# A graph layer's gather: two of 28 slots made by TensorE instead of fetched, with another prologue

## The chip, the cores and the metric

One core of one Trainium2 chip. Its engines are named as in the profile: PE (TensorE; PEld are its weight loads), DVE (VectorE), ACT (ScalarE), POOL (GpSimd) and SP (SyncE, which here only issues DMAs). The metric is the time of one execution of the whole kernel on the device, in microseconds (us).

## The reference

There are N = 3125 nodes of C = 256 features and E = 50000 edges, sorted by their target `dst`. Everything is float32.

```python
ln1  = layernorm(x)                                        # no scale, no shift
num  = segment_sum(ln1[src] * edge_weight[:, None], dst)   # for each target node
wsum = maximum(segment_sum(edge_weight, dst), 1e-8)
o    = ln1 @ W_self.T + (num / wsum[:, None]) @ W_neigh.T + gnn_bias
x    = x + o / maximum(norm(o, axis=-1), 1e-12)
h    = layernorm(x)
for _ in range(30):                                        # "the layers"
    h = h + 0.01 * tanh(h);  h = h * sigmoid(h)
    h = layernorm(h) * ln_w + ln_b
    h = h @ W.T + b
out  = x + h
```

## The kernel before

**Prologue.** The nodes are cut into NT = 28 tiles of P = 112 rows (row t*112 + p lies in tile t, partition p), four tiles to a group, seven groups. SP loads x group by group. DVE computes the statistics of a group (`x_stats`, L538), ACT the deviation (L414), DVE the factors (`x_factors`, L549), and ACT writes the normalised rows into `work` (L421); DVE writes those of the last group (L580). SP stores the rows to the scratch tensor `ln1_scratch` in DRAM (L328), from which they will be gathered. Edge tables are 98 rows of 256 entries twice; the second half is loaded as 97 rows and a short tail (`load_edges`, L292). PE transposes these tables, so that one column holds 128 edges. DVE makes the group tables (L519: first target and number of windows of each group of 256 edges), folds the weights and makes their fp16 parts; PE transposes the weights (L813 on) and ACT evicts them (L426). POOL clears `numT`, the transposed sum over edges (L347).

**The gather loop** (L349, L433, L655, L861) has 14 bodies of 14 groups of edges. A group is 256 edges, two slots of 128. POOL fetches for each slot the 128 rows of `ln1_scratch` named by one column of `idx`, by one indirect DMA (L356); slot r of the ring `gath` has 28 places, so a body fills the ring once. For each group DVE makes a weighted one-hot of 64 columns for both slots (`make_onehot`, L634), PE multiplies the fetched rows with it (`window`, L838: four fp32 products, eight instructions), and DVE adds the window to `numT` (`add_window`, L641). Further windows of a group (L667 on, L872 on) did not occur with these inputs: L643 ran 196 times. At every second group DVE copies four columns of `srcT` to `idx` (L681), which lets POOL fetch those slots for the next body (`s_idx`). In between, twice per body, ACT copies a tile of `work` to `row_slot`, PE transposes it, ACT evicts it, and PE multiplies it with W_self (`self_product`, L853); DVE adds the bias into `y_sb` (L646). The one-hot for a group is made one group ahead; PE waits for the slots' fetches (`s_g`) and for the one-hot (`s_oh`). At the turn of a body PE and DVE load the 28 table entries of the next body into registers (L657, L864).

**After the loop.** PE multiplies `numT` tile by tile with W_neigh (L890), DVE divides by the weight sums and adds (L697), then follow residual and statistics, and 30 layers (L915 to L951 on PE), the last product by rows (L931), the result (L766) and the stores.

The order of work is written out by hand on each engine, with semaphores; nothing is planned by a program.

Of the kernel before, what the change touches and what calls it, by code (L numbers as in the profile page):

```python
# [29 lines left out]
F16 = mybir.dt.float16  # L30
I32 = mybir.dt.int32
ALU = mybir.AluOpType
# [4 lines left out]
def gnn_ffn_kernel(nc, x, src, dst, edge_weight, w_self, w_neigh, gnn_bias, ln_w, ln_b, w_ffn, b_ffn, out):  # L37
# [14 lines left out]
    FULL = (NT - 1) * P  # L52
    TAIL = N - FULL
    TAIL_A = 96
# [14 lines left out]
    assert GROUPS % RG == 0 and RING % SEG == 0 and 1 << W_SHIFT == W and TAIL_A < TAIL <= P and NT == 2 * BODIES  # L69
# [3 lines left out]
    with ExitStack() as ctx:  # L73
# [15 lines left out]
        iota_f = sb("iota_f", [128, SPAN])  # L89

# [66 lines left out]
        psS = ps[:, 6, 0:128]  # L157

# [4 lines left out]
        s_x = [sem(f"x_loaded_{g}") for g in range(NG)]  # L163
        s_par = sem("parameters_loaded")
# [24 lines left out]
        s_go = sem("gathers_go")  # L189
        s_win = sem("window_product")  # L190
# [14 lines left out]
        s_sd = sem("deviation_ready")  # L205
# [32 lines left out]
        LEAD = 2  # L238
        BIAS_AT = (2, 3, 4, 5, K_LAST - 5, K_LAST - 3, K_LAST - 1)

# [3 lines left out]
        def move_rows(eng, dram, tile, g, s, store):  # L244

            def move(d, t):
                if store:
                    eng.dma_start(d, t).then_inc(s, 16)
                else:
                    eng.dma_start(t, d).then_inc(s, 16)  # L250

            full = dram[0:FULL, :].rearrange("(t p) c -> p t c", p=P)
            if g < NG - 1:
                move(full[:, rows_of(g), :], tile[:, rows_of(g), :])
            else:
                move(full[:, g * GT:NT - 1, :], tile[:, g * GT:NT - 1, :])
                move(dram[FULL:FULL + TAIL_A, :], tile[0:TAIL_A, NT - 1, :])
                move(dram[FULL + TAIL_A:N, :], tile[TAIL_A:TAIL, NT - 1, :])

# [29 lines left out]
        RUNS = [(0, BODIES, 2)]  # L289
        TRANSPOSE_AT, PRODUCT_AT, SUM_AT = (2, 9), (4, 11), (5, 12)  # L290

        def load_edges(eng, table, tile, s):  # L292
# [5 lines left out]
            eng.dma_start(tile[0:RQ - 1, 1, :], rest).then_inc(s, 16)  # L298
# [8 lines left out]
        def _(sp):  # L307
            for g in range(NG):
                if g == NG - 1:
                    sp.wait_ge(s_touch, 2)  # L310
                move_rows(sp, x, x_sb, g, s_x[g], False)
            load_edges(sp, dst, small_i, s_dst)
            fill_edges(sp, dst, small_i, s_dst)
            for m, w in enumerate((w_self, w_neigh, w_ffn)):
                sp.dma_start(w_raw[:, m, :, :], w.rearrange("(k p) c -> p k c", p=128)).then_inc(s_par, 16)
# [6 lines left out]
            ln1_out = ln1_dram.rearrange("(t p) c -> p t c", p=P)  # L322
# [677 lines left out]
```

## Time and profile before

| | us |
|---|---|
| median of 3 runs | 1402.97 (1401.31 to 1405.85) |
| profiled execution | 1404.68 |
| span of its trace | 1402.9 |
| PE busy | 1230.4 |
| DVE busy | 960.2 |
| POOL busy | 1100.1 |
| ACT busy | 757.8 |

How to read it: the span goes from the first to the last instruction of the trace. Busy times are those of one engine, and engines run beside each other. PE's is no measure of how well it is used, since its instructions overlap and the clock changes: the granted clock is a mean over a stretch of two levels, 1.2 and 2.4 GHz, given as a share of the upper one. In the rows, "[0.30 <-issue]" is idle time of the engine before the instruction and what ended it; "issue" means that it waited for nothing that the profile shows. A merged row ("x16") runs from the first one's start to the last one's end, so it holds the last one's own length; the next may start before that.

### The profile page before, as it was taken

The page shows a single profiled execution, that of the slowest core. Times are in us where ns is not written, and L with a number is a line of the kernel's source. Part 1 is how long each engine was busy: PE and PEld are TensorE (multiplying, and loading weights), DVE is VectorE, ACT ScalarE, POOL GpSimd, SP SyncE. Part 2 cuts the span into 40 slices and gives each one's busy share as a digit, 9 for nine tenths or more (in the row PEclk, how much of TensorE's full clock was granted, in tenths as well). Part 3 has the DMA queues.
Part 4 walks back from the last instruction along what each step waited for, and adds up shares of the span by engine and source line. Part 5 has one row for each costly group of instructions (what it writes and reads, how often), then busy time and mean ns, then how long its engine had stood idle before and what let it go on. Part 6 is the DMA issues. An engine that isn't in the chain of part 4 may idle for free.

```text
span 1402.9 us, 35012 instructions
## 1 busy us (share of the span) xinstructions
PE 1230.4 (88%) x12112; PEld 889.5 (63%) x12113; DVE 960.2 (68%) x1849; ACT 757.8 (54%) x1438; POOL 1100.1 (78%) x1271
## 2 busy tenths in 40 slices
PE   0688877788778787589999999999999999999997
PEld 0678777777777676456666666666666666666657
DVE  6544333333333335878888888888888888888886
ACT  4100000000000002778888888888888888888882
POOL 2677777777777773488888888888888888888896
PEclk9955555555555558789999999999999999999999
DMA  7433333333333330000000000000000000000003
GB/s 190 125 106 106 106 106 106 106 106 106 106 106 106 106 106 24 1 2 3 0 0 0 0 0 0 0 0 0 0 0 0 0 0 0 0 0 0 0 1 92
DMA packets 31072, 63.65 MB, mean 45 GB/s; under 512 B 7343, under 2 KB 18436, under 8 KB 30980
## 3 DMA queue, kind: packets, MB, share of 16 engines
q0 software_dynamic: 18816, 51.41, 12.7%
q1 hardware_dynamic: 11738, 10.96, 2.8%
q14 instruction: 77, 0.63, 0.1%
q10 hardware_dynamic: 426, 0.40, 0.1%
q8 instruction: 15, 0.25, 0.1%
HBM read 56.33 MB, written 6.41 MB: 45 GB/s over the span
## 4 chain that ended last, share of the span: by engine, by line
PE 65%; POOL 16%; issue 8%; DVE 6%; DMA 2%; DVEq 1%; ACT 0%; ACTq 0%; POOLq 0%
PE ps L915 32%; POOL gath L356 14%; PE ps L947 13%; PE ps L788 9%; PE ps L843 7%; PE ps L857 2%; DMA gath<-ln_scratch,idx 1%; PE ps L931 1%; DMA src_i<-in_src_dram 1%; DVEq L657 1%; DVE x_sb L704 1%; POOL x_sb L375 1%; DVE y_sb L697 1%; POOL rstep L386 1%; DVE st L708 1%
## 5 line engine op out<-in xcount | busy, mean ns | idle before, releaser
L356 POOL DMA_INDIRECT gath<-ln_scratch,idx x392 | 371.3, 947 | 150.9 <-issue 141.8
L843 PE MATMUL ps<-onehot,gath 128*128 128x64 f32 x1568 | 337.7, 399 | 95.2 <-DVE onehot L637 61.7
L843 PEld LDWEIGHTS ps<-onehot,gath 128*128 128x128 f32 x1568 | 326.4, 310 | 116.6 <-DVE onehot L637 79.3
L391 POOL TENSOR_TENSOR gath<-work,iota_f 128x896 f16<-128x896 f32 x210 | 398.6, 1899 | 0.6 <-DVE iota_f L759 0.6
L915 PE MATMUL ps<-iota_f,w 128*128 128x448 f16 x1624 | 375.1, 354 | 0.0
L464 ACT ACTIVATE gath<-ps,bcol 128x448 f32<-128x448 f32 x406 | 254.1, 626 | 97.0 <-PE ps L915 97.0
L439 ACT COPY lnT<-ps 128x224 f32<-128x224 f32 x28 | 9.7, 346 | 458.0 <-PE ps L788 458.0
L474 ACT ACTIVATE numT<-gath,bcol 128x448 f32<-128x448 f32 x406 | 246.5, 656 | 0.0
L915 PEld LDWEIGHTS ps<-iota_f,w 128*128 128x128 f16 x1624 | 159.3, 98 | 114.4 <-issue 1.3
L756 DVE TENSOR_TENSOR work<-numT,ps 128x896 f32<-128x896 f32 x210 | 225.0, 1072 | 3.1 <-PE ps L788 3.1
L386 POOL TENSOR_TENSOR rstep<-vstep,mhalf 128x4 f32<-128x4 f32 x210 | 211.5, 1007 | 18.7 <-POOL vstep L383 4.4
L759 DVE TENSOR_TENSOR iota_f<-numT,ps 128x896 f16<-128x896 f32 x210 | 225.7, 1075 | 0.0
L737 DVE TENSOR_TENSOR gath<-ps,gath 128x896 f32<-128x896 f32 x210 | 221.1, 1053 | 2.5 <-ACT gath L464 2.5
L915 PE MATMUL ps<-gath,w 128*128 128x448 f16 x812 | 220.7, 354 | 0.0
L482 ACT ACTIVATE gath<-numT 128x896 f32<-128x896 f32 x210 | 199.4, 950 | 2.0 <-issue 0.3
L643 DVE TENSOR_TENSOR numT<-numT,ps 128x128 f32 x196 | 56.4, 288 | 191.6 <-PE ps L843 191.1
L637 DVE TENSOR_SCALAR onehot<-iota_f,dstT,wT 128x64 f32<-128x64 f32 x394 | 108.5, 331 | 80.7 <-issue 69.4
L788 PE MATMUL ps<-ident,rstep 128*128 128x128 f32 x840 | 137.5, 287 | 6.4 <-POOL rstep L386 6.3
L752 DVE STREAM_TRANSPOSE stats<-ps 128x128 f32<-128x128 f32 x210 | 66.5, 317 | 106.0 <-PE ps L947 106.0
L947 PE MATMUL ps<-numT,ones_c 128*32 128x112 f32 x3360 | 125.2, 267 | 8.6 <-ACT gath L482 8.5
L947 PEld LDWEIGHTS ps<-numT,ones_c 128*32 128x32 f32 x3360 | 74.0, 109 | 85.7 <-issue 80.8
L915 PEld LDWEIGHTS ps<-gath,w 128*128 128x128 f16 x812 | 79.7, 98 | 74.7 <-issue 0.9
(119 smaller groups left out, 906.9 us busy)
## 6 DMA issues: line engine op xcount, KB each, us to landing
gath<-ln_scratch,idx POOLq DMA_INDIRECT x392, 2.7
ln_scratch<-work SPq DMA_DIRECT2D x7, 448.0 KB, 5.8
x_sb<-in_x_dram SPq DMA_DIRECT2D x6, 448.0 KB, 11.4
out_dram<-x_sb SPq DMA_DIRECT2D x6, 448.0 KB
x_sb<-in_x_dram SPq DMA_DIRECT2D x1, 336.0 KB
out_dram<-x_sb SPq DMA_DIRECT2D x1, 336.0 KB
w_raw<-in_L_gnn_W_self_dram SPq DMA_DIRECT2D x1, 256.0 KB, 3.1
w_raw<-in_L_gnn_W_neigh_dram SPq DMA_DIRECT2D x1, 256.0 KB, 3.5
```

Of the source, the lines that this page charges most:

```text
L356: nc.gpsimd.indirect_dma_start(out=gath[:, r, :], out_offset=None, in_=ln1_dram[:, :], in_offset=bass.IndirectOffsetOnAxis(ap=idx[:, r:r + ...
L386: nc.gpsimd.tensor_tensor(rstep[:, r, :], vstep[:, r, :], mhalf[:, :], ALU.pow).then_inc(s_rs, 1)
L391: nc.gpsimd.tensor_tensor(loT[:, g, :, :], hnT[:, g, :, :], hiT[:, g, :, :], ALU.subtract).then_inc(s_lo, 1)
L464: nc.scalar.activation(uT[:, i % 2, c, :], psZ[:, (i % 2) * KC + c, 0:B], ACT.Tanh, bias=zero_col[:, 0:1] if first else bcol[:, c:c + 1], ...
L474: nc.scalar.activation(sT[:, (i - 1) % NG, c, :], uT[:, (i - 1) % 2, c, :], ACT.Silu, bias=zero_col[:, 0:1] if first else bcol[:, c:c + 1] ...
L737: nc.vector.tensor_tensor(uT[:, i % 2, :, :], psZ[:, (i % 2) * KC:(i % 2 + 1) * KC, 0:B], uT[:, i % 2, :, :], ALU.add).then_inc(s_u, 1)
L756: nc.vector.tensor_tensor(strips(hnT[:, g, :, :]), strips(sT[:, g, :, :]), factors(r), ALU.mult).then_inc(s_hn, 1)
L759: nc.vector.tensor_tensor(strips(hiT[:, g, :, :]), strips(sT[:, g, :, :]), factors(r), ALU.mult).then_inc(s_hi, 1)
L788: return nc.tensor.transpose(o, i, ident[0:n, 0:n])
L843: mm = nc.tensor.matmul(psB[:, j % 2, c * W:(c + 1) * W], rows, onehot[:, j % 2, h, :], start=(h == 0), stop=(h == 1))
L915: mm = nc.tensor.matmul(psZ[:, (i % 2) * KC + d, 0:B], w16[:, wp, c, d * 128:(d + 1) * 128], (loT if part else hiT)[:, g, c, :], start=(n ...
L947: mm = nc.tensor.matmul(o, ones_c[:, row, :], nodes[:, j, :, :], start=(n == 0), stop=(n == len(parts) - 1), tile_position=(0, 32 * j))
```

## The change

Rows are laid out anew: partition p holds the 28 consecutive rows p*28 to p*28+27, so that a load or store moves 4 KB pieces; 111 partitions are full (PB), the last one has 17 rows. Loads are split at partition 96 (PA) between SP and ACT. The edge tables' 97 rows go as 96 and 1; edge weights move from ACT's queue to SP's. POOL makes the factors of the first normalisation with pow, one group after the other, instead of ACT and DVE; ACT normalises five groups (NA) and DVE two. The normalised rows go to `y_sb` instead of `work`. ACT clears `numT`. `work` is used for two fp16 parts of the normalised rows, high (ACT) and low (DVE).

In the loop, slots 4 and 18 are no longer fetched (but for slot 4 of the first body). For each of them PE sums 28 pairs of one-hot products over all 28 tiles: the one-hot (node number equals source number) is the stationary operand, the fp16 high and low parts are the moving one. The 28 tiles are cut into 7 chunks of 4 (`dense_chunk`); one chunk stands behind each window, those for slot 18 in the first seven groups of the body that uses it, those for slot 4 in the last seven of the body before. For each chunk DVE makes a one-hot of 4 x 128 columns (`dense_onehot`) from `ps_src`, the 128 source numbers spread over the partitions, which PE writes once per slot (`spread_sources`). ACT copies a finished slot into the ring (`dense_rows`). The last body stands as a loop of its own, since it makes only slot 18.

```diff
+        parts = work_all[:, :, :].rearrange("p t c -> p (t c)").bitcast(F16).rearrange("p (m t c) -> p m t c", m=2, t=NT)
+        hot = sb("hot", [P, 2, GT, 128], F16)
+        node_id = sb("node_id", [P, NT])
+        srcF = sb("srcF", [128, 2, BODIES])
+        src_col = sb("src_col", [128, 2])
...
+        psD = ps[:, 7, :].rearrange("p (a c) -> p a c", a=2)
...
+        DENSE = (4, 18)
+        HALF = RG // 2
...
-            eng.dma_start(tile[0:RQ - 1, 1, :], rest).then_inc(s, 16)
+            eng.dma_start(tile[0:PA, 1, :], rest[0:PA, :]).then_inc(s, 16)
+            eng.dma_start(tile[PA:RQ - 1, 1, :], rest[PA:RQ - 1, :]).then_inc(s, 16)
...
-                if g == NG - 1:
-                    sp.wait_ge(s_touch, 2)
-                move_rows(sp, x, x_sb, g, s_x[g], False)
+                sp.dma_start(x_sb[0:PA, rows_of(g), :], row_blocks(x)[0:PA, rows_of(g), :]).then_inc(s_x[g], 16)
             load_edges(sp, dst, small_i, s_dst)
             fill_edges(sp, dst, small_i, s_dst)
+            sp.wait_ge(s_dve, 1)
+            load_edges(sp, edge_weight, rows_w, s_wts)
...
-            ln1_out = ln1_dram.rearrange("(t p) c -> p t c", p=P)
+            ln1_out = ln1_dram.rearrange("(p t) c -> p t c", t=NT)
             for g in range(NG):
-                if g < NG - 1:
+                if g < NA:
                     sp.wait_ge(s_ln1, (g + 1) * GT)
                 else:
-                    sp.wait_ge(s_ln1v, GT)
-                sp.dma_start(ln1_out[:, rows_of(g), :], work[:, rows_of(g), :]).then_inc(s_ln1w, 16)
+                    sp.wait_ge(s_ln1v, (g - NA + 1) * GT)
+                sp.dma_start(ln1_out[:, rows_of(g), :], y_sb[:, rows_of(g), :]).then_inc(s_ln1w, 16)
...
+                sp.dma_start(row_blocks(out)[0:PA, rows_of(g), :], x_sb[0:PA, rows_of(g), :]).then_inc(s_out, 16)
+                sp.dma_start(row_blocks(out)[PA:PB, rows_of(g), :], x_sb[PA:PB, rows_of(g), :]).then_inc(s_out, 16)
+                if g == LASTG:
+                    sp.dma_start(last_partition(out), x_sb[PB:P, 0:REST, :]).then_inc(s_out, 16)
...
-            nc.gpsimd.memset(numT[:], 0.0).then_inc(s_num, 1)
+            pool.wait_ge(s_cst, 3)
+            for g in range(NG):
+                rows = rows_of(g)
+                pool.wait_ge(s_var, g + 1)
+                nc.gpsimd.tensor_tensor(rstd[:, rows], var[:, rows], mhalf[0:P, :], ALU.pow).then_inc(s_rec0, 1)
+                pool.wait_ge(s_rec0, 2 * g + 1)
+                nc.gpsimd.tensor_tensor(sd[:, rows], mv[:, rows, 0], rstd[:, rows], ALU.mult).then_inc(s_rec0, 1)
+                pool.wait_ge(s_rec0, 2 * g + 2)
+                nc.gpsimd.tensor_scalar(shift[:, rows], sd[:, rows], -1.0, SHIFT, ALU.mult, ALU.add).then_inc(s_rec, 1)
 
             pool.wait_ge(s_ln1w, 16 * NG)
+            def gather(r, signal):
+                nc.gpsimd.indirect_dma_start(
+                    out=gath[:, r, :], out_offset=None, in_=ln1_dram[:, :],
+                    in_offset=bass.IndirectOffsetOnAxis(ap=idx[:, r:r + 1], axis=0)).then_inc(signal, 16)
+            pool.wait_ge(s_idx, DENSE[0] // SEG + 1)
+            gather(DENSE[0], s_g[DENSE[0]])
             with pool.Fori(0, BODIES) as i:
                 for seg in range(SEGS):
 
                     pool.wait_ge(s_idx, i * SEGS + (seg + 1))
                     pool.sem_inc(s_go, 1)
                     for r in range(seg * SEG, (seg + 1) * SEG):
-                        nc.gpsimd.indirect_dma_start(
-                            out=gath[:, r, :], out_offset=None, in_=ln1_dram[:, :],
-                            in_offset=bass.IndirectOffsetOnAxis(ap=idx[:, r:r + 1], axis=0)).then_inc(s_g[r], 16)
+                        if r not in DENSE:
+                            gather(r, s_g[r])
...
-            load_edges(act, src, src_i, s_src)
-            fill_edges(act, src, src_i, s_src)
-            act.wait_ge(s_dve, 1)
-            load_edges(act, edge_weight, rows_w, s_wts)
-            def deviation(g):
-                act.wait_ge(s_var, g + 1)
-                nc.scalar.activation(sd[:, rows_of(g)], var[:, rows_of(g)], ACT.Sqrt).then_inc(s_sd, 1)
-            deviation(0)
-            for g in range(NG - 1):
-                deviation(g + 1)
-                act.wait_ge(s_rec, 3 * g + 3)
+            act.dma_start(x_sb[PB:P, 0:REST, :], last_partition(x)).then_inc(s_xe, 16)
+            for g in range(NG):
+                if g == LASTG:
+                    load_edges(act, src, src_i, s_src)
+                    fill_edges(act, src, src_i, s_src)
+                    act.wait_ge(s_touch, 2)
+                act.dma_start(x_sb[PA:PB, rows_of(g), :], row_blocks(x)[PA:PB, rows_of(g), :]).then_inc(s_x[g], 16)
+            for g in range(NA):
+                act.wait_ge(s_rec, g + 1)
                 for t in range(g * GT, (g + 1) * GT):
-                    nc.scalar.activation(work[:, t, :], x_sb[:, t, :], ACT.Identity, bias=shift[:, t:t + 1],
+                    nc.scalar.activation(y_sb[:, t, :], x_sb[:, t, :], ACT.Identity, bias=shift[:, t:t + 1],
                                          scale=rstd[:, t:t + 1]).then_inc(s_ln1, 1)
+            act.wait_ge(s_pad, 1)
+            nc.scalar.copy(numT[:, :, :].rearrange("p k n -> p (k n)"),
+                           zero_col[:, 0:1].broadcast_to([128, KC * SPAN])).then_inc(s_num, 1)
+            for g in range(NG):
+                if g >= NA:
+                    act.wait_ge(s_ln1v, (g - NA + 1) * GT)
+                else:
+                    act.wait_ge(s_ln1, (g + 1) * GT)
+                nc.scalar.copy(parts[0:P, 0, rows_of(g), :], y_sb[:, rows_of(g), :]).then_inc(s_high1, 1)
...
+            def dense_rows(a, i, chunks, signal):
+                act.wait_ge(s_dense, i * RG + (chunks + 1))
+                nc.scalar.copy(gath[:, DENSE[a], :], psD[:, a, :]).then_inc(signal, 1)
+            act.wait_ge(s_ln1v, (NG - NA) * GT)
+            act.wait_ge(s_srcF, 2)
+            act.wait_ge(s_g[DENSE[0]], 16)
+            act.sem_inc(s_dA, 1)
+            for first, end, tiles in RUNS:
                 with act.Fori(first, end) as i:
+                    if end < BODIES:
+                        nc.scalar.copy(src_col[:, :], srcF[:, :, bass.ds(i + 1, 1)].rearrange("p a i -> p (a i)")).then_inc(s_col, 1)
                     for u in range(tiles):
-                        nc.scalar.copy(row_slot[:, u, :], work[:, bass.ds(i * 2 + u, 1), :].rearrange("p a c -> p (a c)")).then_inc(s_row, 1)
+                        nc.scalar.copy(row_slot[:, u, :], y_sb[:, bass.ds(i * 2 + u, 1), :].rearrange("p a c -> p (a c)")).then_inc(s_row, 1)
                         act.wait_ge(s_xT, i * 2 + (u + 1))
                         nc.scalar.copy(lnT[:, u, :, :], psA[:, u, 0:KC * P].rearrange("p (k n) -> p k n", k=KC)).then_inc(s_xTe, 1)
+                        if u == 0:
+                            dense_rows(1, i, HALF, s_dB)
+                    if end < BODIES:
+                        dense_rows(0, i, RG, s_dA)
...
+                if g >= NA:
+                    dve.wait_ge(s_rec, g + 1)
+                    for t in range(g * GT, (g + 1) * GT):
+                        nc.vector.tensor_scalar(y_sb[:, t, :], x_sb[:, t, :], rstd[:, t:t + 1], shift[:, t:t + 1],
+                                                ALU.mult, ALU.add).then_inc(s_ln1v, 1)
...
+                    for a in range(2):
+                        nc.vector.tensor_copy(srcF[:, a, :], psA[:, 0, 0:GROUPS].rearrange("p (i j) -> p j i", j=RG)[:, DENSE[a] // 2, :]).then_inc(s_srcF, 1)
+                if g == 5:
                     dve.wait_ge(s_idxE, 3)
...
+            def dense_onehot(n, c):
+                nc.vector.tensor_tensor(hot[:, c, :, :], ps_src.unsqueeze(1).broadcast_to([P, GT, 128]),
+                                        node_id[:, rows_of(n)].unsqueeze(2).broadcast_to([P, GT, 128]),
+                                        ALU.is_equal).then_inc(s_hot, 1)
+            for g in range(NG):
+                dve.wait_ge(s_high1, g + 1)
+                nc.vector.tensor_tensor(parts[0:P, 1, rows_of(g), :], y_sb[:, rows_of(g), :], parts[0:P, 0, rows_of(g), :],
+                                        ALU.subtract).then_inc(s_low1, 1)
             dve.wait_ge(s_pad, 6)
             dve.wait_ge(s_cst, 3)
             make_onehot(onehot[:, 0, :, :], 0, None, s_oh)
+            dve.wait_ge(s_node, 1)
+            dve.wait_ge(s_sbc, 1)
+            dense_onehot(0, 0)
...
+                        if end < BODIES or j + 1 < HALF:
+                            if (j + 1) % HALF == 0:
+                                dve.wait_ge(s_sbc, i * 2 + (j + 1) // HALF + 1)
+                            dve.wait_ge(s_dense, g + 1)
+                            dense_onehot((j + 1) % HALF, (j + 1) % 2)
...
+            def spread_sources(column):
+                transpose(ps_src, column.broadcast_to([128, P]), 128).then_inc(s_sbc, 1)
+            def dense_chunk(a, j):
+                n = j % HALF
+                for t in range(GT):
+                    for m in range(2):
+                        mm = nc.tensor.matmul(psD[:, a, :], hot[:, j % 2, t, :], parts[0:P, m, n * GT + t, :],
+                                              start=(n == 0 and t == 0 and m == 0), stop=(n == HALF - 1 and t == GT - 1 and m == 1))
+                mm.then_inc(s_dense, 1)
+            pe.wait_ge(s_srcF, 2)
+            spread_sources(srcF[:, 1, 0:1])
+            pe.sem_inc(s_dense, 1)
...
+                            if 2 * j + h in DENSE:
+                                pe.wait_ge((s_dA, s_dB)[DENSE.index(2 * j + h)], i + 1)
+                            else:
+                                pe.wait_ge(s_g[2 * j + h], i * 16 + 16)
...
+                        if end < BODIES or j < HALF:
+                            pe.wait_ge(s_hot, g + 1)
+                            if end < BODIES and j % HALF == HALF - 1:
+                                a = 1 if j >= HALF else 0
+                                pe.wait_ge(s_col, i + 1)
+                                spread_sources(src_col[:, a:a + 1])
+                            if j < HALF:
+                                pe.wait_ge(s_low1, j + 1)
+                            if j % HALF == 0:
+                                pe.wait_ge(s_dB if j else s_dA, i + 1)
+                            dense_chunk(1 if j < HALF else 0, j)
...
+            num_tile = numT[:, :, 0:NT * P].rearrange("p k (n t) -> p k t n", t=NT)
```

## Rows read from the trace of the kernel before

**Rows 1.** The page's slices of the span: POOL's busy tenths, TensorE's granted clock in tenths.
```profile
POOL 2677777777777773488888888888888888888896
...
PEclk9955555555555558789999999999999999999999
```
**Rows 2.** Costliest groups of the page, the gather's line: busy us, mean ns, idle before.
```profile
L356 POOL DMA_INDIRECT gath<-ln_scratch,idx x392 | 371.3, 947 | 150.9 <-issue 141.8
```
**Rows 3.** Timeline around the turn of a body: start us, us, engine, line, operation, [idle before].
```profile
115.62 0.53 DVE L637 TENSOR_SCALAR onehot<-iota_f,dstT,wT 128x64 f32<-128x64 f32 x2
...
116.17 0.29 DVE L643 TENSOR_TENSOR numT<-numT,ps 128x128 f32 x1
116.57 0.17 DVE L681 COPY idx<-srcT 128x4 int32 x1
...
120.69 0.94 POOL L356 DMA_INDIRECT gath<-ln_scratch,idx  x1 [0.30 <-issue]
...
121.96 0.54 DVE L637 TENSOR_SCALAR onehot<-iota_f,dstT,wT 128x64 f32<-128x64 f32 x2 [5.22 <-issue]
```
**Rows 4.** Timeline of the prologue.
```profile
5.46 1.41 DVE L542 BATCH_NORM_STATS2 st<-x_sb 112x6 f32<-112x256 f32 x4 [3.04 <-DMA x_sb<-in_x_dram]
...
17.06 0.18 DVE L553 RECIPROCAL rstd<-sd 112x4 f32<-112x4 f32 x1 [6.60 <-ACT sd L414]
...
26.53 1.40 DVE L542 BATCH_NORM_STATS2 st<-x_sb 112x6 f32<-112x256 f32 x4
...
28.93 1.39 DVE L542 BATCH_NORM_STATS2 st<-x_sb 112x6 f32<-112x256 f32 x4
...
31.94 1.38 DVE L580 TENSOR_SCALAR work<-x_sb,rstd,shift 112x256 f32<-112x256 f32 x4
...
33.24 0.42 DVE L522 CAST rows_d<-small_i 98x512 f32<-98x512 int32 x1
...
41.56 1.22 POOL L356 DMA_INDIRECT gath<-ln_scratch,idx  x1 [31.84 <-issue]
...
49.31 0.75 DVE L618 TENSOR_TENSOR w<-wT_all,w 128x512 f16<-128x512 f32 x1
...
55.19 5.38 PE L843 MATMUL ps<-onehot,gath 128*128 128x64 f32 x24 [3.02 <-issue]
```
**Rows 5.** Chain that ended last, in order of time: start us, us, what.
```profile
536.72 5.40 PE ps L890 x16
...
1387.99 10.49 PE ps L931 x96
```
**Rows 6.** Timeline of PE, a self product and windows at either level of the clock.
```profile
180.55 1.99 PE L857 MATMUL ps<-wT_all,lnT 128*112 128x256 f32 x4
...
183.72 1.10 PE L843 MATMUL ps<-onehot,gath 128*128 128x64 f32 x8 [0.24 <-DMA gath<-ln_scratch,idx]
187.08 1.97 PE L843 MATMUL ps<-onehot,gath 128*128 128x64 f32 x8 [2.26 <-DMA gath<-ln_scratch,idx]
```
**Rows 7.** Timeline of PE, two windows and the operation behind them.
```profile
88.73 3.68 PE L843 MATMUL ps<-onehot,gath 128*128 128x64 f32 x16 [4.45 <-DVE onehot L637]
92.20 0.58 PE L788 MATMUL ps<-ident,row_slot 112*128 112x112 f32 x2
```
**Rows 8.** Stretches: length, busy of PE, PEld, DVE, ACT, POOL, granted clock, DMA share, GB/s.
```profile
180.00:184.00 4.00, 3.76 (x19) 3.19 (x18) 1.26 (x5) 0.00 (x0) 3.09 (x4) 0.67 0.39 109
...
188.00:192.00 4.00, 1.66 (x8) 1.47 (x9) 1.06 (x5) 0.00 (x0) 2.83 (x3) 0.50 0.36 101
```
**Rows 9.** Timeline of DVE at the end of the kernel, two operations of 896 elements.
```profile
1380.87 1.09 DVE L756 TENSOR_TENSOR work<-numT,ps 128x896 f32<-128x896 f32 x1 [0.30 <-PE ps L788]
1381.87 1.08 DVE L759 TENSOR_TENSOR iota_f<-numT,ps 128x896 f16<-128x896 f32 x1
```
**Rows 10.** Timeline of PE at the entry of the layers, dense fp16 products.
```profile
608.20 1.70 PE L915 MATMUL ps<-iota_f,w 128*128 128x448 f16 x4
...
614.18 0.92 PE L915 MATMUL ps<-iota_f,w 128*128 128x448 f16 x4
```

More of the change, by code:

```diff
@@ L51, in gnn_ffn_kernel @@
     B = GT * P
-    FULL = (NT - 1) * P
-    TAIL = N - FULL
-    TAIL_A = 96
+    PA = 96
+    PB = N // NT
+    REST = N - PB * NT
     W = 64
@@ L68, in gnn_ffn_kernel @@
     assert GT == 4 and NG == 7 and SPAN >= N + W and SPAN >= NT * P and NT == NG * GT and C == 256 and 0 < LAST <= EG
[L69 removed]
+    assert GROUPS % RG == 0 and RING % SEG == 0 and 1 << W_SHIFT == W and PA < PB == P - 1 and NT == 2 * BODIES
     ln1_dram = nc.dram_tensor("ln1_scratch", [NT * P, C], F32, kind="Internal").ap()
@@ L189, in gnn_ffn_kernel @@
         s_go = sem("gathers_go")
+        s_node = sem("node_numbers_made")
+        s_srcF = sem("dense_sources_kept")
+        s_high1 = sem("ln1_high_parts")
+        s_low1 = sem("ln1_low_parts")
+        s_col = sem("dense_source_columns_ready")
+        s_sbc = sem("dense_sources_spread")
+        s_hot = sem("dense_onehot_ready")
+        s_dense = sem("dense_chunk_product")
+        s_dA = sem("dense_first_slot_filled")
+        s_dB = sem("dense_second_slot_filled")
         s_win = sem("window_product")
@@ L238, in gnn_ffn_kernel, with row_blocks, last_partition @@
         LEAD = 2
+        NA = 5
         BIAS_AT = (2, 3, 4, 5, K_LAST - 5, K_LAST - 3, K_LAST - 1)
+        LASTG = (REST - 1) // GT
         def rows_of(g):
             return slice(g * GT, (g + 1) * GT)
[L244 to L252, printed above, removed]
-            if g < NG - 1:
[L254 to L258, printed above, removed]
+        def row_blocks(dram):
+            return dram[0:PB * NT, :].rearrange("(p t) c -> p t c", t=NT)
+        def last_partition(dram):
+            return dram[PB * NT:N, :].rearrange("(a t) c -> a t c", a=1)
         def ffn_slots(slot, eng, layer_step=None):
@@ L547, in x_stats @@
                 nc.vector.tensor_scalar(var[:, rows_of(g)], mv[:, rows_of(g), 1], LN_EPS, None, ALU.add).then_inc(s_var, 1)
-            def x_factors(g):
-                rows = rows_of(g)
-                dve.wait_ge(s_sd, g + 1)
-                nc.vector.reciprocal(rstd[:, rows], sd[:, rows]).then_inc(s_rec, 1)
-                dve.wait_ge(s_rec, 3 * g + 1)
-                nc.vector.tensor_tensor(sd[:, rows], mv[:, rows, 0], rstd[:, rows], ALU.mult).then_inc(s_rec, 1)
-                dve.wait_ge(s_rec, 3 * g + 2)
-                nc.vector.tensor_scalar(shift[:, rows], sd[:, rows], -1.0, SHIFT, ALU.mult, ALU.add).then_inc(s_rec, 1)
             per = GROUPS * 2
@@ L577, in _ @@
                         nc.vector.tensor_copy(idx[:, a:a + SEG], srcT[:, a:a + SEG]).then_inc(s_idx, 1)
-            dve.wait_ge(s_rec, 3 * NG)
-            for t in range(NT - GT, NT):
-                nc.vector.tensor_scalar(work[:, t, :], x_sb[:, t, :], rstd[:, t:t + 1], shift[:, t:t + 1],
-                                        ALU.mult, ALU.add).then_inc(s_ln1v, 1)
             group_tables()
@@ L889, in _ @@
                 for k in range(KC):
-                    mm = nc.tensor.matmul(psN[0:P, t % ZB, 0:C + 1], numT[:, k, t * P:(t + 1) * P], neighT[:, k, :],
+                    mm = nc.tensor.matmul(psN[0:P, t % ZB, 0:C + 1], num_tile[:, k, t, :], neighT[:, k, :],
                                           start=(k == 0), stop=(k == KC - 1))
```

33 lines of the change are left out of this document (16 added, 17 removed).

## The prediction

> **What bounds the kernel now.** I read the slices of the page first. Left to right there are three stages: a prologue of one slice and a half, a gather stage in which POOL stands at 7 and TensorE's granted clock at 5 tenths, and from slice 15 the layers, where the clock goes to 9 [rows 1]. The change touches the first two. In the gather stage a full POOL digit would be the sign of a bound, and 7 is not full; so the next view is the group of the gather's line. It has 392 fetches of 0.947 us busy, and the idle time in front of them is nearly all "issue" [rows 2]. One fetch starts 1.25 us after the other, with 0.30 us between them that nothing fills (the POOL line) [rows 3]. 392 x 1.25 = 490 us, from the first at 41.56 [rows 4] to about 532; the layer product after the loop starts at 536.72 [rows 5]. So POOL's issue pace sets this stage: 28 x 1.25 = 35.1 us per body, 14 bodies.
>
> PE is no idle partner, though. At the lower level of its clock (1.2 of 2.4 GHz) eight window products read 1.97 us, the last one's way out included [rows 6], and sixteen of them are followed by the next operation after 92.20 - 88.73 = 3.47 us [rows 7], so a window occupies PE for 1.73. With 14 windows, two self products of some 1.8 (1.99 read [rows 6]) and their transposes of 0.35, PE is busy for some 29 of 35 us. At full clock a window reads 1.10 [rows 6]; less the same way out (1.97 - 1.73 = 0.24) it occupies 0.86.
>
> DVE has a pause at the turn of every body: its last one-hot before the turn starts at 115.62, its add at 116.17, its index copy at 116.57, and then nothing until 121.96, 5.22 us of "issue" [rows 3]. PE, which needs that one-hot for its second window, has to wait in it too.
>
> **The prologue.** DVE sits 6.60 us until ACT delivers the first deviation [rows 4]; ACT issues eight DMAs before it computes anything. The change takes deviations off ACT (POOL makes the factors with pow), and loads 97 rows as 96 and 1. The stall goes; what is late next is DVE's own row of statistics. Statistics start at 5.46 when the first x lands; with factors a group took 28.93 - 26.53 = 2.40 [rows 4], of which the three factor operations leave; I take 2.0 (estimate; 2.4 is the upper end, 1.4, the statistics alone, the lower). 7 x 2.0 = 14.0, plus the source casts and copies (about 1.5), two groups normalised on DVE at 1.38 (L580) and 0.6 of index copies: group tables start at 5.5 + 14.0 + 1.5 + 2.8 + 0.6 = 24.4, before at 33.24 [rows 4]. The last ln1 store leaves at about 24 and POOL's first fetch moves from 41.56 to about 30.
>
> That fetch no longer decides. From group tables to the first window pass 55.19 - 33.24 = 21.95 us [rows 4], DVE's tables, weight folds and loop entry, all unchanged, and the change appends seven low parts of 1024 elements and a first dense one-hot. The nearest row for a low part is L618, the same operation on 512 elements, 0.75 [rows 4]; on long tiles DVE starts operations of 896 elements 1.00 us after one another [rows 9], so 1.13 for 1024, 7 x 1.13 = 7.9, bounds 7.0 and 10.5. 24.4 + 21.95 + 7.9 = 54.3. That is when window 1 can start, for which DVE must be in its loop; window 0 needs only what lies before the entry and starts some 2.5 earlier. Before, window 0 started at 55.19 and window 1 1.7 later. So 11 us won on POOL become 2.6 on the path. ACT's new work (zeroing numT, seven high parts; 12 us by estimate, behind five normalised groups that end near 19) lies beside DVE's tables and folds, which last until about 44; uncovered, it would delay the low parts. SP's queue gets the five pieces of edge weights ahead of the parameters (2 us by estimate); DVE wants parameters only 6 us behind its tables, at 30, and SP has issued all of them before 20, since it waits for nothing in front of them any more.
>
> **The loop.** POOL loses 2 fetches in each body and makes one ahead: 365 x 1.25 = 457 us instead of 490, 32.6 per body. In exchange PE gets 14 dense chunks per body (8 products, 256 columns, fp16), DVE 14 dense one-hots (512 elements from PSUM), ACT two copies of 256 elements, and PE two one-column transposes.
>
> A chunk's price is in the trace: L931 has the same moving shape, 96 products in 10.49 us at full clock [rows 5], 0.109 each, 0.87 per chunk. At the lower level it is twice that, 1.75: four products of L915 read 1.70 there against 0.92 at full clock [rows 10], way out included in both. One dense one-hot: 512/896 of 1.00 plus the fixed part gives 0.60; L618 alone reads 0.75, and half of 0.60 would be a lower end. I take 0.60, the pace of the nearest long rows.
>
> Now the chain of one body with PE at full clock, from window 1 to window 1 of the next body. PE: 13 windows x 0.86 + 12 chunks x 0.87 + self products and transposes 2.1 (half of twice 1.8 and 0.35) + two spreads 0.1 = 23.8. Then, behind window 13: add 0.40 (116.57 - 116.17 [rows 3]) with 0.25 to see the signal, one-hot 0.60, index copy 0.17, the pause 5.05 behind it, next one-hot 0.55 (116.17 - 115.62) = 7.0. Sum 30.8, under POOL's 32.6. In this stretch DVE needs 0.55 + 0.40 + 0.60 + an index copy every second time = 1.65 per group against PE's 1.73: about level, so any slip of DVE shows.
>
> **PE's clock.** What the rows show: in the loop the granted clock rose only right behind a self product (L857), 14 times of 28 (one is the product at 180.55 [rows 6]), and was at 0.50 again some four us later (0.67 in 180 to 184, 0.50 in 188 to 192 [rows 8]); it never lived through a turn. At the entry of the layer stack PE idled, ran dense fp16 products at the lower level from 608.20 until about 613, and has stayed at full clock from there on [rows 1, 10]. The dense chunks are such products, so I expect the clock to rise in every body and to fall in the 4 to 5 us in which PE has little to do at the turn. About 5 us of dense work at the lower level is one group and a half (1.73 + 1.75 each); with windows between them I take two. A group at the lower level costs 0.87 + 0.88 = 1.75 more than at full clock, but DVE's 1.65 is hidden in it; two cost 3.5: 34.3 per body. The Trainium skill ("TensorE: Matmul & The Clock Gate", Part 1) says that the half clock is the default, that sustained activity releases it and idling takes it back; that speaks against adding work to PE in a loop with such a turn, and the trace agrees on both (0.50 at the turn [rows 8], the slices of 9 from the layers on [rows 1]).
>
> End of the loop: window 1 at 54.3, thirteen bodies x 34.3 = 446, a last body with only six more chunks (13 x 0.86 + 6 x 0.87 + 2.1 + 3.5 = 22.0), and 2.4 (estimate: add, sum, add) from the last window to the layer product: 524.7. Before: 536.7 [rows 5]. Gain 12.0.
>
> **Behind the loop** nothing is on the path: weights read from numT with a stride (PE has 1 to 2 us of slack per group there, DVE sets the pace), stores in 4 KB pieces with one or two issues more. 0, bounds -1 and +3.
>
> Against the profiled execution's own 1404.68 (span 1402.9 and 1.8 around it), 1.7 above the median of the runs: 1404.7 - 12.0 = 1392.7. I say 1392.
>
> **Rivals.**
> 1. *The clock lives through the turns.* For: in the layer product stage it stayed at 1.00 over pauses of 1.7 us. Against: it fell at each turn of the loop so far. Then the chain is 30.8 and POOL bounds: 30 + 457 = 487, plus the 4.8 from its last fetch (41.56 + 371.3 + 150.9 - 31.8 of first wait = 532.0 [rows 2, 4]) to the layer product: 492; a few waits for indices add up to 10. Time 1360 to 1370, say 1366.
> 2. *DVE becomes the bound (slower).* Place: the one-hot between add and index copy. Its iteration is 1.65 by my price; up to 1.73 it is hidden behind PE. If the operation reads 0.75 and the new waits cost 0.1, it is 1.90: 0.17 x 12 groups x 13.5 bodies = 28 on top of 1392: 1420. It decides from an iteration of 1.80 on (12.0 / 162 groups = 0.07 over 1.73). For: pauses of half a us by "issue" are strewn over DVE's loop already. Against: operations of 896 elements follow each other without a gap [rows 9].
> 3. *The clock rises late (slower).* If window and chunk in turn don't raise it and only the self product at the fifth group does, behind which it stays up, 4.5 groups are slow: 30.8 + 7.9 = 38.7 per body, 54.3 + 13 x 38.7 + 26 + 2 = 585: 1453. If it never rises, a body takes some 55 and the time is past 1650. For: the whole gather stage, with PE busy for 29 of 35 us, stood at 5 tenths [rows 1]. Against: it did rise behind half of the self products.
> 4. *Nothing won:* PE waits for the two copied slots (s_dA, s_dB), which ACT fills late because it is held by its transposes. A slot has two groups' time or more between its last chunk and its window; it would cost 1 us per body: 1405.
>
> **How the numbers follow.** Forecast 0.42, rivals 0.20, 0.18, 0.16 (0.04 of it never), 0.04. A measurement of this kernel tells 0.3% from no change, 4.2 us: under 1398.8 is faster, over 1407.2 slower. The forecast's spread (10 us to either side, for the turn and the number of slow groups) puts 0.36 under, 0.06 within; rival 1 is under; rival 2 starts at break-even: 0.04 within, 0.14 slower; rival 3 slower; rival 4 0.03 within, 0.01 slower. Faster 0.56, same 0.13, slower 0.31. The range reaches from rival 1's lower end, 1358, to past rival 2, 1425; rival 3 is left out. The forecast's own range is 1382 to 1402.
>
> **What would show it.** Right: POOL's first fetch near 30 and the first window near 52; slices with PEclk at 7 to 8 in the loop; the clock at 0.50 behind each turn for two groups; POOL with waits for index copies (bodies of 34 us, not 32.6); L890 at 524. Wrong: a clock of 0.5 all along (rival 3), DVE without gaps and PE waiting for the dense one-hot (rival 2), bodies of 32.6 with POOL waiting for nothing (rival 1).

## The result, and the profile after

The changed kernel takes 1428.32 us (median of four runs, 1423.96 to 1432.42) against 1402.43 for the kernel before in the same session: ratio 1.0185, 95% interval 1.016 to 1.021. It is slower by 26 us. The forecast was 1392, and the range up to 1425 missed the median by 3 us.

The profiled execution took 1432.42, its span is 1430.6. The page's slices, POOL's busy tenths and the granted clock, and POOL's group among the costliest:

```profile
POOL 4776666666666663468888888888888888888886
...
PEclk9987777777777779969999999999999999999999
...
L379 POOL DMA_INDIRECT gath<-ln_scratch,idx x365 | 350.2, 959 | 175.8 <-issue 96.0
```

POOL fell from 7 to 6 in the gather stage, although the clock rose from 5 to 7 [rows 1]. It issues 27 fetches fewer and yet stands idle longer in front of them, 175.8 us against 150.9 [rows 2]. The waits of the loop's steady part (95 to 540 us; columns: us in total, times, longest) say for what. Apart from its own issue pace, POOL waits for DVE's index copies, which come once per two groups, and DVE waits for PE's windows. So PE sets the pace.

```profile
POOL gath L379 <- DVE idx L749: 73.3, 48, 3.8
```
```profile
DVE numT L691 <- PE ps L911: 137.2, 132, 2.5
```

The layer product, first thing behind the loop, by its line (min/median/max ns, first and last start):

```profile
L988 PE MATMUL ps<-neighT,numT x112: 377/379/573, 565.8 to 600.5; 128*112 128x257 f32 x112
```

It starts 29.1 us later than before [rows 5]; from there to the end it is 1430.6 - 565.8 = 864.8 us, before 1402.9 - 536.7 = 866.2. All of the loss is ahead of it, and the prologue isn't the place, as its timeline shows (start us, us, engine, line, operation, [idle before and what ended it]):

```profile
6.27 1.41 DVE L600 BATCH_NORM_STATS2 st<-x_sb 112x6 f32<-112x256 f32 x4 [0.98 <-DMA x_sb<-in_x_dram]
...
16.89 1.41 DVE L600 BATCH_NORM_STATS2 st<-x_sb 112x6 f32<-112x256 f32 x4 [2.83 <-DMA x_sb<-in_x_dram]
...
26.98 0.42 DVE L578 CAST rows_d<-small_i 98x512 f32<-98x512 int32 x1
...
31.20 1.21 POOL L379 DMA_INDIRECT gath<-ln_scratch,idx  x1 [5.56 <-DMA ln_scratch<-y_sb]
...
46.29 8.03 DVE L708 TENSOR_TENSOR work<-y_sb,work 112x1024 f16<-112x1024 f32 x7
...
54.83 1.97 PE L911 MATMUL ps<-onehot,gath 128*128 128x64 f32 x8 [8.20 <-DVE onehot L685]
```

POOL starts 10 us earlier than before [rows 4], the first window (54.83) 0.4 earlier. What remains is the loop, and there every body has the same picture. PE's timeline at one turn, and the clock in stretches of 4 us (length, PE's busy time, granted clock, DMA share, GB/s):

```profile
243.21 1.10 PE L911 MATMUL ps<-onehot,gath 128*128 128x64 f32 x8 [1.57 <-issue]
244.14 1.42 PE L937 MATMUL ps<-work,hot 112*128 112x256 f16 x8
247.13 1.97 PE L911 MATMUL ps<-onehot,gath 128*128 128x64 f32 x8 [1.57 <-DVE onehot L685]
248.89 1.91 PE L937 MATMUL ps<-work,hot 112*128 112x256 f16 x8
250.60 1.81 PE L911 MATMUL ps<-onehot,gath 128*128 128x64 f32 x8
252.20 1.92 PE L937 MATMUL ps<-work,hot 112*128 112x256 f16 x8
253.91 0.58 PE L856 MATMUL ps<-ident,row_slot 112*128 112x112 f32 x2
...
259.21 1.91 PE L937 MATMUL ps<-work,hot 112*128 112x256 f16 x8
260.92 1.43 PE L925 MATMUL ps<-wT_all,lnT 128*112 128x256 f32 x4
262.19 1.00 PE L911 MATMUL ps<-onehot,gath 128*128 128x64 f32 x8
263.02 1.04 PE L937 MATMUL ps<-work,hot 112*128 112x256 f16 x8
263.90 1.00 PE L911 MATMUL ps<-onehot,gath 128*128 128x64 f32 x8
```
```profile
240.00:244.00 4.00, 2.42 (x21) 1.00 0.36 106
244.00:248.00 4.00, 2.43 (x15) 0.58 0.34 100
248.00:252.00 4.00, 4.00 (x22) 0.50 0.37 103
...
256.00:260.00 4.00, 4.00 (x21) 0.50 0.19 57
260.00:264.00 4.00, 4.00 (x28) 0.78 0.30 91
264.00:268.00 4.00, 4.00 (x40) 1.00 0.13 35
```

The clock falls to 0.50 inside chunk 0 of the new body. From window 1 on PE has no gap, windows (L911) and chunks (L937) follow one another, and yet they run at half clock for four groups, until the first self product (L925); behind it the clock is at 1.00 to the next turn. A group at half clock takes 253.91 - 250.60 = 3.31 us (where the next operation starts), one at full clock 263.90 - 262.19 = 1.71. This is so at all 12 turns within the loop of thirteen bodies, and the clock is at half for 17.1 us behind each. The turn into the last body, which is a loop of its own, has one pause of 1.22 us on PE (ahead of 543.30), and the clock doesn't fall there. The first one-hot behind DVE's pause comes at 95.87, 133.56, 171.30 and so on to 509.42: 37.60 us per body, where 34.3 was forecast.

### The profile page after: what moved, and what is told of

Read it like the earlier page. It is cut to its first block, busy times and chain, and to the rows that moved or that the text cites. A ratio compares the mean times of both kernels' runs of the same rounds, so it can differ in the third digit from the quotient of the medians.

```text
span 1430.6 us, 38662 instructions
## 1 busy us (share of the span) xinstructions
PE 1313.5 (92%) x13651; PEld 953.4 (67%) x13652; DVE 1070.1 (75%) x2030; ACT 777.5 (54%) x1475; POOL 1083.6 (76%) x1265
## 4 chain that ended last, share of the span: by engine, by line
PE 84%; DVE 6%; issue 4%; POOL 2%; DVEq 2%; DMA 1%; ACT 0%; ACTq 0%; POOLq 0%
PE ps L1013 31%; PE ps L937 13%; PE ps L911 13%; PE ps L1045 13%; PE ps L856 9%; PE ps L925 2%; DVEq L719 2%; PE ps L1029 1%; DMA x_sb<-in_x_dram 1%; DVE x_sb L772 1%; DVE y_sb L765 1%; POOL x_sb L409 1%; POOL rstep L420 1%; DVE onehot L685 1%; DVE st L776 1%
## 5 line engine op out<-in xcount | busy, mean ns | idle before, releaser
L379 POOL DMA_INDIRECT gath<-ln_scratch,idx x365 | 350.2, 959 | 175.8 <-issue 96.0
L911 PE MATMUL ps<-onehot,gath 128*128 128x64 f32 x1568 | 243.2, 309 | 47.7 <-DVE onehot L685 27.6
L911 PEld LDWEIGHTS ps<-onehot,gath 128*128 128x128 f32 x1568 | 237.6, 230 | 62.0 <-DVE onehot L685 32.7
L937 PE MATMUL ps<-work,hot 112*128 112x256 f16 x1512 | 247.1, 318 | 0.0
L937 PEld LDWEIGHTS ps<-work,hot 112*128 112x128 f16 x1512 | 176.7, 121 | 31.0
L478 ACT COPY gath<-ps 128x256 f32<-128x256 f32 x27 | 10.0, 372 | 251.6 <-PE ps L937 251.6
L856 PE MATMUL ps<-ident,rstep 128*128 128x128 f32 x840 | 137.5, 286 | 8.0 <-POOL rstep L420 7.9
L702 DVE TENSOR_TENSOR hot<-ps,node_id 112x512 f16<-112x512 f32 x189 | 130.6, 691 | 8.6 <-PE ps L937 4.8
```

The source lines that it names most:

```text
L379: nc.gpsimd.indirect_dma_start(out=gath[:, r, :], out_offset=None, in_=ln1_dram[:, :], in_offset=bass.IndirectOffsetOnAxis(ap=idx[:, r:r + ...
L856: return nc.tensor.transpose(o, i, ident[0:n, 0:n])
L911: mm = nc.tensor.matmul(psB[:, j % 2, c * W:(c + 1) * W], rows, onehot[:, j % 2, h, :], start=(h == 0), stop=(h == 1))
L937: mm = nc.tensor.matmul(psD[:, a, :], hot[:, j % 2, t, :], parts[0:P, m, n * GT + t, :], start=(n == 0 and t == 0 and m == 0), stop=(n == ...
```

## The experiments

The theory: the time went to groups that run at 1.2 GHz behind each turn until a self product raises the clock, in a chain that the chunks made PE's. Rivals: DVE's added one-hots bound the loop; the pause at the turn is itself the cost; the new prologue costs time. Ratios are against the kernel before; runs e1 to e4 and e5 to e8 each shared a session. The last two columns are from the profiled execution: mean from turn to turn, and mean stretch at half clock behind a turn where that was steady. The profiled execution of the change is the slowest of its four, that of e6 the fastest.

| run | median us | 95% of the ratio | layer product at | body | half clock |
|---|---|---|---|---|---|
| the change | 1428.32 | 1.016 to 1.021 | 565.8 | 37.60 | 17.1 |
| e1 prologue alone | 1392.78 | 0.989 to 0.995 | 526.8 | 34.64 | nearly all |
| e2 128 rows | 1361.96 | 0.968 to 0.972 | 495.9 | 31.31 | |
| e3 self product early | 1397.12 | 0.993 to 0.997 | 530.6 | 35.06 | 11.2 |
| e4 turn filled | 1361.46 | 0.967 to 0.972 | 496.4 | 31.23 | 0 |
| e5 128 made, 112 used | 1426.64 | 1.014 to 1.021 | 559.6 | 36.92 | |
| e6 self product late | 1472.14 | 1.047 to 1.051 | 601.1 | 39.86 | 21.4 |
| e7 filled before the turn | 1373.04 | 0.972 to 0.986 | 509.4 | 32.45 | |
| e8 128 rows and filled | 1363.82 | 0.970 to 0.974 | 495.5 | 31.18 | |

**e1: the prologue alone.** The loop is that of before: 28 fetches per body.

```diff
-                        if r not in DENSE:
-                            gather(r, s_g[r])
+                        gather(r, s_g[r])
...
-                            dense_chunk(1 if j < HALF else 0, j)
```

> The reordered prologue alone: all 28 slots are fetched by POOL, no high and low parts, no one-hot products. Theory (the time went to groups that run at 1.2 GHz behind each turn of the body, in a chain that the dense chunks made PE's): without chunks POOL's issue pace is the bound again, 31.2 + 392 x 1.25 + 4.8 = 526 for the layer product (565.8 with the change, 536.7 before), 1392 to 1396 in all. Rival (the new prologue, its stores or its row order cost time in or behind the loop): 1405 or more.

Measured 1392.78, the layer product at 526.8. The reordered prologue is no loss but a gain of 12 us, as long as POOL sets the pace. So the loss lies in what the change does in the loop.

**e2: the same chunks over 128 partitions.** The sources are spread and the one-hots made over 128 partitions too, and ACT zeroes partitions 96 to 127 of the parts before it writes the high ones.

```diff
-        hot = sb("hot", [P, 2, GT, 128], F16)
+        hot = sb("hot", [128, 2, GT, 128], F16)
...
-                        mm = nc.tensor.matmul(psD[:, a, :], hot[:, j % 2, t, :], parts[0:P, m, n * GT + t, :],
+                        mm = nc.tensor.matmul(psD[:, a, :], hot[:, j % 2, t, :], parts[:, m, n * GT + t, :],
...
+            nc.scalar.copy(work_all[96:128, :, :].rearrange("p t c -> p (t c)"),
+                           zero_col[96:128, 0:1].broadcast_to([32, NT * C])).then_inc(s_zero, 1)
```

> The whole change, with the dense chunks contracted over 128 partitions rather than 112 (the last 16 are zeros; ACT zeroes 32 partitions of the parts in the prologue, some 6 us, beside DVE's tables). Same count and shape of instructions. If the place at which the clock rises depends only on the self product, nothing moves: 1428, body 37.6 us. If the chunks come to raise it by themselves, behind group 1 or 2 of the body, two to three groups of 1.58 us are won in each of 13 bodies: 1365 to 1390. If DVE's one-hot bounds (rival), no change or slower by 128/112 of nothing: 1428.

1361.96, 66 us below the change and better than the best case that was expected. The timeline of PE at the start of the loop:

```profile
56.18 1.97 PE L915 MATMUL ps<-onehot,gath 128*128 128x64 f32 x8 [8.20 <-DVE onehot L689]
57.94 1.92 PE L941 MATMUL ps<-work,hot 128*128 128x256 f16 x8
59.65 1.38 PE L915 MATMUL ps<-onehot,gath 128*128 128x64 f32 x8
60.87 1.04 PE L941 MATMUL ps<-work,hot 128*128 128x256 f16 x8
```

The first chunk takes 1.92, the second 1.04: the clock rises within the second window, 7 us before the first self product (67.09). At the first turn it falls and is back behind the second group (half clock from 88 to 95); then it stays at 1.00 through eight turns, with PE's pauses of some 1.6 us still there, and falls for 3.4 us at two of the three that follow (371 and 436). DVE's work is the same as in the change, and it kept up with bodies of 30.7 us (turns at 122.44, 153.16, 183.83), so DVE was not the bound.

**e3 and e6: the self product earlier and later.** One line each (the comments name the run): the transposes of a body's first tile, its self product and its sum change place together; nothing is added or removed.

```diff
-        TRANSPOSE_AT, PRODUCT_AT, SUM_AT = (2, 9), (4, 11), (5, 12)
+        TRANSPOSE_AT, PRODUCT_AT, SUM_AT = (1, 9), (2, 11), (3, 12)      # e3
+        TRANSPOSE_AT, PRODUCT_AT, SUM_AT = (4, 9), (6, 11), (7, 12)      # e6
```

> The whole change, with the first self product of a body at its third group rather than its fifth (transposes at the second). Nothing is added or removed. Theory (clock rises only behind the self product): it rises two groups earlier, 2 x 1.58 = 3.2 us per body in 13 bodies = 41 us: 1387, body 34.4 us. Rivals (DVE's one-hot is the bound; the pause at the turn itself is the cost): the order of PE's work is nothing to them, 1428.

> The whole change, with the first self product of a body at its seventh group rather than its fifth (transposes at the fifth, sum at the eighth). Theory (the clock rises behind the self product and nothing else in a body): two more groups at half clock, 2 x 1.58 = 3.2 us per body, in 13 bodies 41 us: body 40.8, 1469. If window and chunk in turn raise the clock by themselves a little later, it rises before the product and the time is between 1428 and 1445. If the product's place doesn't matter (rivals): 1428.

1397.12 and 1472.14: moving one tile's transposes and product moves the time by 75 us, which no rival allows. The median of e6 is as expected (1469), while at the layer product of the profiled executions the loss is 601.1 - 565.8 = 35.3 us; e3 won 31 us rather than 41. In e3 the rise doesn't always come in the product itself, as here, where one more window runs at half clock behind it:

```profile
134.03 1.92 PE L925 MATMUL ps<-wT_all,lnT 128*112 128x256 f32 x4
135.74 1.81 PE L911 MATMUL ps<-onehot,gath 128*128 128x64 f32 x8
137.34 1.21 PE L937 MATMUL ps<-work,hot 112*128 112x256 f16 x8
138.38 1.00 PE L911 MATMUL ps<-onehot,gath 128*128 128x64 f32 x8
```

And in e6 the clock rose in 4 of the 11 bodies from turn to turn ahead of the product, in the window behind the tile's transposes (L856, float32 too):

```profile
152.16 1.92 PE L937 MATMUL ps<-work,hot 112*128 112x256 f16 x8
153.87 0.58 PE L856 MATMUL ps<-ident,row_slot 112*128 112x112 f32 x2
154.24 1.55 PE L911 MATMUL ps<-onehot,gath 128*128 128x64 f32 x8
155.63 1.04 PE L937 MATMUL ps<-work,hot 112*128 112x256 f16 x8
...
158.33 1.03 PE L925 MATMUL ps<-wT_all,lnT 128*112 128x256 f32 x4
```

So "the self product and nothing else" was too narrow: it is the tile's transposes and product. The transposes alone don't always do it: in the change two more groups ran at half clock behind them at all 12 turns (253.91, above). Ahead of both, windows and 112-row chunks raised the clock at no turn of the three kernels, over four groups in e6. The dose agrees: above the 30.7 us of a body at full clock, e3, the change and e6 lose 4.4, 6.9 and 9.2 us per body with 11.2, 17.1 and 21.4 us at half clock, 0.39, 0.40 and 0.43 per us.

**e4, e7, e8: the turn filled.** Needless fp16 products of 512 columns over 128 rows; nothing reads their result. The cut shows e4; e7 has the eight behind chunk 13 alone (j == RG - 1), and e8 is e2 with the lines of e4.

```diff
+            def fill(n):
+                for _ in range(n):
+                    nc.tensor.matmul(psA[:, 1, :], w16[:, 0, 0, 0:128], w16[:, 0, :, :].rearrange("p k c -> p (k c)"),
+                                     start=True, stop=True)
...
                             dense_chunk(1 if j < HALF else 0, j)
+                        if end < BODIES and j in (0, RG - 1):
+                            fill(8 if j == 0 else 8)
```

> The whole change, with 16 needless fp16 products of 512 columns per body on PE, 8 behind chunk 13 and 8 behind chunk 0, where PE waits at the turn (some 1.7 us each eight at full clock). Their result is used by nothing. Theory: the clock stays at 1.00 through the turn, no group runs at half clock, POOL bounds with 32.6 us per body: 54.8 + 13 x 32.6 + 22 + 2.4 = 503 for the layer product, 1366 to 1372. Rival (the turn's pause costs, not the clock): PE's added work lengthens the turn by up to 3.5 us per body, 1428 to 1470.

1361.46, under the 1366 to 1372 that were expected. The turn, in PE's timeline (L944 are the needless products):

```profile
239.52 1.89 PE L944 MATMUL ps<-w 128*128 128x512 f16 x8
241.32 1.10 PE L911 MATMUL ps<-onehot,gath 128*128 128x64 f32 x8
242.25 1.04 PE L937 MATMUL ps<-work,hot 112*128 112x256 f16 x8
243.13 1.89 PE L944 MATMUL ps<-w 128*128 128x512 f16 x8
245.27 1.11 PE L911 MATMUL ps<-onehot,gath 128*128 128x64 f32 x8 [0.25 <-DVE onehot L685]
```

Two pauses of 1.6 us are now one of 0.25. The clock stayed at 1.00 through all turns and fell at 484 us, in the last body behind its last chunk; 47 us of useless products (13 x 3.6) won 67. The pause of DVE is as long as ever, so the turn itself is not the cost. Whether the clock stays up because the pauses are filled or because products over 128 rows were added, this run doesn't tell: in its first body the clock rose within the first eight of them.

```profile
58.47 3.05 PE L944 MATMUL ps<-w 128*128 128x512 f16 x8
61.36 1.00 PE L911 MATMUL ps<-onehot,gath 128*128 128x64 f32 x8
```

> The needless products behind chunk 13 alone, 8 per body; none behind chunk 0. Tells which of PE's two pauses at the turn (1.6 us in front of window 0, 1.6 us and more in front of window 1) takes the clock. If the fall needs both pauses together: the clock stays up and the time is near 1361. If the second pause alone takes it: it falls behind chunk 0 as with no filling, body 37.6, 1428.

Neither: 1373.04, with runs from 1366 to 1386. The clock fell at the first three turns, then lived through eight in a row (bodies of 30.7 us), and fell at the next: at the last in the pause in front of window 1 (452), at the first three within 2 us behind the start of that window (97, 134, 172). With half the filling the fall is no longer the rule.

**e5: what made 128 rows different.** e2 but for one line: everything is made over 128 partitions, and the products read 112.

```diff
-                        mm = nc.tensor.matmul(psD[:, a, :], hot[:, j % 2, t, :], parts[:, m, n * GT + t, :],
+                        mm = nc.tensor.matmul(psD[:, a, :], hot[0:P, j % 2, t, :], parts[0:P, m, n * GT + t, :],
```

> All that the run with 128 rows has (the sources spread and the one-hots made over 128 partitions, the zeroed rows, ACT's extra copy), but the chunk products read 112 of the partitions again. Open is what kept the clock up there: the chunks' 128 rows, or another moment of the turns that the extra copy brought with it. If it is the rows: the clock falls at each turn again and rises behind the first self product, body 37.6 us, 1428. If it was the moment of the turns: 1362 again.

1426.64, the change's time again, with the fall at each of the 12 turns. The rise came at 10 of them with the self product and at 2 behind the tile's transposes, after 10.2 us at half clock. The products' rows made the difference, not the extra copy or the moment.

> 128 rows and the 16 needless products together. Both alone came to POOL's issue pace (layer product at 495.9 and 496.4 us), so nothing should be left to win: 1358 to 1363, with the clock at 1.00 from the first body to the last turn. If groups at half clock still cost anything in the run with 128 rows (its clock fell at four turns), up to 3 us less.

1363.82, just over the 1358 to 1363 that were expected. Nothing is left to win together, since POOL bounds: the last bodies of e4 take 32.5 us (turns at 337.46 and 434.97, three bodies), where 26 fetches at 1.25 make 32.5. The version to keep is e2, 3.0% (2.8 to 3.2) under the kernel before and 4.6% under the change (1361.96 / 1428.32, medians of two sessions), without needless products.

## Why the prediction was wrong

The forecast was a gain of 12 us, and the kernel lost 26; the prediction gave 0.31 to slower and 0.56 to faster. The forecast and the profiled execution differ by 1432.4 - 1392.7 = 39.7 us: 41.1 at the layer product (565.8 against 524.7), less 1.4 behind it.

- **The step that failed is "two groups at the lower clock".** It rested on the layers' entry, where about 5 us of dense fp16 products raised the clock [rows 10], and took the chunks for "such products". Those products contract 128 rows, the chunks 112; e2 against e5 shows that this decides here. Measured are 6.9 us per body (37.6 less 30.7), as much as 4.3 groups at 1.60 (3.31 - 1.71), in place of 3.5, two groups at 1.75. From window 1 of the first body to that of the last it makes 58.3 to 544.5, 486.2 us, where thirteen bodies of 34.3 are 446: +40.3. The rows also said that every rise of the loop before came right behind a self product; that was the better guide, and rival 3 was built on it. Rival 3 came true in kind; its 38.7 per body was 1.1 high, 1453 was 25 high, and it had 0.16, of which 0.04 was for a clock that never rises.
- **The body at full clock was right.** 30.8 was worked out for the chain, and e2 and e7 show 30.7. Some of that is luck: the pause behind the index copy is 5.22 by [rows 3], where the sum has 5.05, and it measures 4.3 to 4.9 in these runs, while the dense one-hot was taken too short (below). POOL's floor of 32.6 shows as 32.5 at the end of e4. In e2 rival 1 is the kernel that runs: 1366 forecast, 1362 measured; bodies come faster than POOL's 32.6 at first because it has fetched ahead since 30 us.
- **Rival 2 fell.** The dense one-hot reads 0.69, above the 0.60 taken; it lies in the wait for PE, and in e2 DVE with the same work carries bodies of 30.7. Its group on the page of the change:

```profile
L702 DVE TENSOR_TENSOR hot<-ps,node_id 112x512 f16<-112x512 f32 x189 | 130.6, 691 | 8.6 <-PE ps L937 4.8
```

- **The prologue:** low parts 8.03 for 7.9, POOL's start 31.2 for 30, group tables 26.98 for 24.4, window 1 at 58.3 for 54.3. The tables' 2.6 hold a late start of the statistics (6.27 for 5.46) and a wait of 2.83 for the fifth group of x; the statistics themselves were a little shorter than taken. Low parts, one-hots and loop entry behind the tables make the first window 3.0 late, and window 0 with its chunk at half clock takes 3.5 us to window 1 in place of 2.5. So 4.0 of the 41.1. The statement that POOL's earlier start "no longer decides" held for the change, where PE sets the pace; e1 and e2, where POOL does, collect it.
- **The last body** with what follows took 21.3 (544.5 to 565.8) for 24.4, -3.1: it starts behind a short turn, at full clock. **Behind the loop** 0 was forecast, -1.4 measured.

The Trainium skill ("TensorE: Matmul & The Clock Gate", "HAM oscillation — how this bites in real kernels") describes a loop whose clock falls in the wait for a DMA between two stretches of products, so that each stretch starts at the lower clock, and advises to order the products so that PE stays busy. The trace agrees on the fall, with a wait for DVE in place of one for a DMA: 17.1 us at half clock behind each turn of the change, none behind those of e4, whose pauses are filled. It isn't the whole: in e2 the pauses stayed and the clock lived through eight turns. And the sustained work that the prediction counted on wasn't enough: from 247.13 to 260.92 PE of the change had no gap, and the clock was at 0.50.

## What to carry to other kernels

When work moves to PE, price it at the clock that the stretch will have, and read from the trace which operation stood ahead of each rise, its rows too: products that look alike need not act alike on the clock. Before pricing the new bound, look at the loop's turn; with two pauses of 1.6 us there the clock fell, which cost 6.9 us per body behind them, and operands padded from 112 to 128 partitions, or useless products in the pause, took all of it back. A faster prologue is worth its microseconds only where the engine it starts sets the pace.

## What was not expected of the hardware

**Rows of a product and the clock.** The same eight products of 256 columns take 0.87 at full clock (one start to the next) over 112 partitions as over 128. With 128 rows (e2) the clock rose within the first two groups and lived through eight turns in a row; with 112 (the change) it stayed at half for four groups without a gap. Why is open: no run here tells a number of rows in between, or windows and chunks in another order.

**DVE's low parts slow POOL's fetches.** POOL's timeline in the change, beside DVE's seven low parts at 46.29 to 54.3 (above):

```profile
45.22 0.95 POOL L379 DMA_INDIRECT gath<-ln_scratch,idx  x1 [0.30 <-issue]
46.47 1.87 POOL L379 DMA_INDIRECT gath<-ln_scratch,idx  x1 [0.30 <-issue]
48.64 1.97 POOL L379 DMA_INDIRECT gath<-ln_scratch,idx  x1 [0.30 <-issue]
50.91 1.97 POOL L379 DMA_INDIRECT gath<-ln_scratch,idx  x1 [0.30 <-issue]
53.18 1.96 POOL L379 DMA_INDIRECT gath<-ln_scratch,idx  x1 [0.30 <-issue]
55.45 0.95 POOL L379 DMA_INDIRECT gath<-ln_scratch,idx  x1 [0.30 <-issue]
```

and in e1, which has no low parts, at the same time:

```profile
46.80 0.94 POOL L379 DMA_INDIRECT gath<-ln_scratch,idx  x1 [0.30 <-issue]
48.05 0.95 POOL L379 DMA_INDIRECT gath<-ln_scratch,idx  x1 [0.30 <-issue]
```

A fetch takes twice as long while DVE subtracts two SBUF operands of 1024 elements, about 1.0 us more for each of four fetches, and is back at 0.95 behind the last of them. Beside the low parts ACT and PE stand idle, but for one transpose of 0.43 on PE, so no other engine is there to slow it. The Trainium skill ("SBUF — State Buffer", "Who interferes with whom") says that DVE and GpSimd share a pair of ports, and that a DVE operation with both inputs in SBUF contends with a GpSimd instruction that reads SBUF; this trace agrees for the low parts, with 1.97 against 0.95. The Trainium skill reports in the same section a probe in which such an operation did not hold up a DMA that GpSimd issues; these indirect fetches, whose indices POOL reads from SBUF, were held up. Not every overlap costs: beside DVE's one subtraction of 512 elements (L666, in e1 L646; two SBUF operands too) a fetch took 0.95 in the change (42.71) and 1.15 in e1 (41.59). At which point a fetch is held up, no run here shows. In e2 and e4 four fetches are longer by 3.3 us together; since POOL bounds their last bodies, that is an estimate of what it costs them. The change, where PE sets the pace, loses nothing by it.
